# Ternary down projection: 45 of 64 weight slabs kept on chip from gate and up on, 19 made in the last stage, one block of look-ahead less

## The chip, the cores and the metric

The kernel runs on the 8 cores of one Trainium2 chip, each with half of one sequence of the batch. The metric is the device time of the slowest core in microseconds (us).

## The reference, cut to what matters

```python
xn = layernorm(x)                                       # x: [4, 2048, 2048]
s = attention(xn)                                       # 16 heads, one k/v head, out projection, layernorm
gate = bitlinear(xn, w_gate); up = bitlinear(xn, w_up)  # [8192, 2048] each
inter = silu(gate) * up
g = silu(bitlinear(fwht(inter), w_down))                # fwht over 8192, w_down: [2048, 8192]
out = x + s * g
# bitlinear: 8-bit activations by the token's absmax, ternary weights: clip(round(w / mean|w|), -1, 1) * mean|w|
```

The ternary value of a weight needs the mean of |w| over the whole matrix first, so each weight matrix is read twice: once for the sum, once to be made ternary.

## The kernel before, in words

A core has 1024 tokens of its own. Three stages follow one another, and every engine waits for all others between them (`end_stage`, `begin_stage`).

Stage 1 is the attention, with the sums of |w_gate| and |w_up| read beside it. The change touches only where some of its buffers lie.

Stage 2 is gate and up, a loop over 64 blocks `oc` of 128 channels. For each block SP (the sync engine's DMA queue) loads a slab of 128x2048 f32 (1 MB) of w_gate and one of w_up into `wraw`, two blocks ahead. ACT (ScalarE) takes the sign of w minus the threshold (`wsg`), DVE (VectorE) makes the ternary fp8 slab `wt` from it (`tern`), PE (TensorE) does `chain(oc, 0)` into `pg`, `hadamard(oc - 1)` into `pz`, and `chain(oc, 1)` into `pu`. Between them: DVE `gs` (pg times a scale), ACT Silu to `sg`, DVE `yv` (pu times sg), ACT `yhi` and DVE `ylo` (yv as two bf16 numbers), then after the Hadamard product ACT and DVE write `z1st` as two bf16 numbers, and SP stores it to `z1_scr` in HBM.

Beside this the down matrix `WdT` (64 slabs of 1 MB) goes through `wdraw`, three slabs deep, by the list `wd_items(oc)`. In blocks 0 to 29 (below: the first half) ACT sums |w| of 64 slabs, 2 or 3 in a block. In blocks 31 to 62 (the second half) it goes through again, 2 slabs in a block: ACT makes `wdsg`, DVE makes the fp8 slab `wd8s` (L874), SP stores it to `wd_scr` in HBM (L366).

SP, ACT, DVE and PE each run one program, written by hand and strictly in order. In a block SP issues `ldgu(oc + 2)`, then for each down item k the load of item k + 2, which waits until item k - 1 has been used, then the store of block oc - 1. ACT issues `yhi` of the last block, the signs of the next, Silu, `z1st`, then the down items. DVE issues `ylo`, `tern` of the next block, `gs`, `z1st`, the down items, `yv`.

Stage 3 goes over 8 windows `w` of 128 tokens, in 8 groups `g` of 1024 channels. `second(w, g)`: SP loads 512 KB into `z1r` (three buffers), PE does the second Hadamard step into `pzw`, ACT copies it to `z2`, DVE takes its absmax (`zmax`). When all 8 groups of a window are there, `scales(w)`, then `quant(w, g)` on DVE, `transp(w, g)` on PE, ACT's copy to `y2T`, and `down(w, g)`: 32 matmuls of 128x512 with `y2T` and the fp8 slabs `wd8`. At a window's end ACT takes Silu from `pd`, DVE multiplies and adds (`residual`), POOL's queue stores the result. In the loop the work runs two windows ahead of `down`: with `down(w, g)` stand `transp(w + 1, g)` and `second(w + 2, g)`. So two rounds without `down` come first, w = -2 and -1 (below: the lead-in). In them SP also loads the 16 MB of `wd8` back from `wd_scr`, 2 MB behind each `z1r` load (L389).

## Time and profile before

| what | us |
|---|---|
| median of 2 runs | 2744.37 (2709.69 to 2779.04) |
| profiled execution, its own time | 2700.96 |
| its span, slowest core (core 6) | 2699.3 |
| spans of the 8 cores | 2662.3 to 2699.3 |
| PE busy | 2135.0 (79%) |
| DVE busy, ACT busy | 1377.3 (51%), 1367.2 (51%) |
| moved by DMA | 574.99 MB, mean 213 GB/s |

The profile is of one execution on its slowest core. A busy share is a mean over three stages with different limits: what a change is worth has to be read in the stage in which it stands. Stage 2 begins at about 883 us of the span and stage 3 at 2045.5 us.

### The profile page before, as it was taken

The page shows a single profiled execution, that of the slowest core. Times are in us where ns is not written, and L with a number is a line of the kernel's source. Part 1 is how long each engine was busy: PE and PEld are TensorE (multiplying, and loading weights), DVE is VectorE, ACT ScalarE, POOL GpSimd, SP SyncE. Part 2 cuts the span into 40 slices and gives each one's busy share as a digit, 9 for nine tenths or more (in the row PEclk, how much of TensorE's full clock was granted, in tenths as well). Part 3 has the DMA queues.
Part 4 walks back from the last instruction along what each step waited for, and adds up shares of the span by engine and source line. Part 5 has one row for each costly group of instructions (what it writes and reads, how often), then busy time and mean ns, then how long its engine had stood idle before and what let it go on. Part 6 is the DMA issues. An engine that isn't in the chain of part 4 may idle for free.

```text
span 2699.3 us, 34836 instructions; the slowest of 8 cores (2662.3 to 2699.3 us)
## 1 busy us (share of the span) xinstructions
PE 2135.0 (79%) x12290; PEld 1089.9 (40%) x12452; DVE 1377.3 (51%) x1369; ACT 1367.2 (51%) x1365; POOL 56.8 (2%) x109
## 2 busy tenths in 40 slices
PE   1446775788997898797978888888883599999995
PEld 1333333565643343343433333333332455555542
DVE  2764222665633555464647777777771433333320
ACT  2655445798945676666655555555551322222210
POOL 0000000000000000000000000000000000000010
PEclk9656997999999998999989999999995799999997
DMA  8566759877758999999997899999977623333221
GB/s 178 183 211 211 168 157 182 278 231 235 231 152 247 299 294 288 286 285 283 290 274 232 272 287 273 279 271 278 283 241 214 230 81 108 110 110 110 79 62 40
DMA packets 154906, 574.99 MB, mean 213 GB/s; under 512 B 12016, under 2 KB 77680, under 8 KB 100208
## 3 DMA queue, kind: packets, MB, share of 16 engines
q1 hardware_dynamic: 145760, 529.74, 65.0%
q0 software_dynamic: 8976, 43.00, 7.5%
q8 instruction: 104, 1.70, 0.3%
q14 instruction: 66, 0.54, 0.1%
HBM read 523.41 MB, written 67.11 MB: 219 GB/s over the span
## 4 chain that ended last, share of the span: by engine, by line
PE 40%; DMA 19%; DVE 17%; ACT 10%; issue 9%; SPq 3%; DVEq 1%; ACTq 0%; POOL 0%; POOLq 0%
PE pd L429 16%; DMA wdraw<-WdT 7%; DMA wraw<-WuT 5%; DVE wd8s L874 5%; DVE wt L831 4%; PE qp L429 4%; PE pwo L429 4%; PE psS L429 3%; PE pav L429 3%; DMA z1r<-z_scr 3%; ACT wsg L1049 3%; DMA wraw<-WgT 2%; SPq L341 2%; ACT wdsg L1090 2%; PE kvp L429 2%
## 5 line engine op out<-in xcount | busy, mean ns | idle before, releaser
L429 PE MATMUL pu<-iaT,wt 128*128 128x512 bf16 x2007 | 477.7, 396 | 2.3 <-issue 0.2
L429 PE MATMUL pg<-iaT,wt 128*128 128x512 bf16 x2006 | 451.7, 380 | 28.1 <-DVE wt L831 23.7
L429 PE MATMUL pd<-wd,y2T 128*128 128x512 fp8e4 x2048 | 456.4, 380 | 13.4 <-ACT sil L1105 13.0
L831 DVE SCALAR_TENSOR_TENSOR wt<-wraw,thrB,wsg 128x2048 fp8e4<-128x2048 f32 x128 | 296.5, 2349 | 75.9 <-ACT wsg L1049 75.2
L429 PEld LDWEIGHTS pu<-iaT,wt 128*128 128x128 fp8e4 x2048 | 208.4, 102 | 266.8 <-issue 44.6
L429 PEld LDWEIGHTS pg<-iaT,wt 128*128 128x128 fp8e4 x2048 | 200.4, 98 | 269.9 <-issue 31.0
L429 PEld LDWEIGHTS pd<-wd,y2T 128*128 128x128 bf16 x2048 | 198.1, 98 | 246.6 <-issue 21.8
L1021 ACT ACTIVATE attnU<-psS,ksc 128x1024 bf16<-128x1024 f32 x256 | 261.8, 1112 | 59.2 <-PE psS L429 58.4
L1049 ACT ACTIVATE wsg<-wraw,thrB 128x2048 bf16<-128x2048 f32 x128 | 250.7, 1994 | 39.5 <-DMA wraw<-WuT 20.4
L1109 ACT COPY y2T<-pt 128x1024 bf16<-128x1024 bf16 x64 | 64.7, 1011 | 311.9 <-PE pt L614 311.9
L907 DVE TENSOR_REDUCE zmx<-z 128x1 f32<-128x1024 f32 x64 | 78.0, 1219 | 273.1 <-ACT z L1117 273.1
L429 PE MATMUL pav<-vT,attnU 128*128 128x129 bf16 x2048 | 167.3, 224 | 45.8 <-DVE oh L784 45.2
L1073 ACT ACTIVATE sg<-gs 128x1024 f32<-128x1024 f32 x64 | 67.6, 1056 | 257.6 <-DVE gs L860 257.6
L429 PEld LDWEIGHTS pav<-vT,attnU 128*128 128x128 bf16 x2048 | 139.8, 99 | 117.7 <-issue 63.0
L429 PE MATMUL pz<-yhi,sh 128*128 128x512 bf16 x124 | 52.5, 423 | 154.4 <-DVE ylo L838 154.4
L760 DVE TENSOR_REDUCE wabs<-wraw 128x1 f32<-128x2048 f32 x64 | 143.3, 2276 | 53.8 <-DMA wraw<-WgT 53.8
L874 DVE SCALAR_TENSOR_TENSOR wd8s<-wdraw,thrB,wdsg 128x2048 fp8e4<-128x2048 f32 x64 | 147.6, 2348 | 21.2 <-ACT wdsg L1090 21.2
L838 DVE TENSOR_TENSOR ylo<-yv,yhi 128x1024 bf16<-128x1024 f32 x64 | 78.4, 1225 | 156.4 <-ACT yhi L1056 156.4
L429 PE MATMUL psS<-qhT,khT 128*128 128x512 bf16 x461 | 145.5, 389 | 12.9 <-issue 7.6
L845 DVE TENSOR_TENSOR z1st<-pz,z1st 128x1024 bf16<-128x1024 f32 x64 | 78.4, 1225 | 147.6 <-ACT z1st L1062 147.6
L1056 ACT CAST yhi<-yv 128x1024 bf16<-128x1024 f32 x64 | 66.3, 1037 | 147.8 <-DVE yv L881 147.8
L1081 ACT ACTIVATE wdsg<-wdraw 128x2048 bf16<-128x2048 f32 x64 | 122.3, 1911 | 36.5 <-DMA wdraw<-WdT 33.9
(128 smaller groups left out, 2112.3 us busy)
## 6 DMA issues: line engine op xcount, KB each, us to landing
wraw<-WgT SPq DMA_DIRECT2D x128, 1024.0 KB, 13.6
wraw<-WuT SPq DMA_DIRECT2D x128, 1024.0 KB, 12.6
wdraw<-WdT SPq DMA_DIRECT2D x128, 1024.0 KB, 11.5
z_scr<-z1st SPq DMA_DIRECT2D x64, 512.0 KB, 12.3
z1r<-z_scr SPq DMA_DIRECT2D x64, 512.0 KB, 4.0
wd_scr<-wd8s SPq DMA_DIRECT2D x64, 256.0 KB, 5.3
wd<-wd_scr SPq DMA_DIRECT2D x8, 2048.0 KB, 26.3
wq<-WqG POOLq DMA_DIRECT2D x4, 2048.0 KB, 22.9
```

The source lines that it names most:

```text
L429: return tensor.matmul(out, w, x, start=start, stop=stop, skip_group_check=skip)
L760: vector.tensor_reduce(wabs[:, k:k + 1], wraw[:, k % 4, :], AX.X, ALU.add, apply_absolute_value=True).then_inc(m_dve, 1)
L831: vector.scalar_tensor_tensor(wt[:, oc % 2, mi, :, :], wraw[:, sl, :], thrB[:, mi:mi + 1], wsg[:, mi, :], ALU.is_gt, ALU.min, saturate=Fal ...
L838: vector.tensor_sub(ylo[:, oc % 2, :], yv[:], yhi[:, oc % 2, :]).then_inc(y_lo, 1)
L845: vector.tensor_sub(z1st[:, oc % 2, :, 1, :], pzw3, z1st[:, oc % 2, :, 0, :]).then_inc(z_lo, 1)
L874: vector.scalar_tensor_tensor(wd8s[:, j % 2, :], wdraw[:, k % 3, :], thrB[:, 2:3], wdsg[:, j % 2, :], ALU.is_gt, ALU.min, saturate=False). ...
L907: vq.at(vector.tensor_reduce(zmx[:, g:g + 1], z2[:, g, :], AX.X, ALU.max, apply_absolute_value=True))
L1021: scalar.activation(attnU[:, n % 8, :], psS[n % 2][:, :], AF.Exp, scale=ksc[:, n % TA:n % TA + 1]).then_inc(s_exp, 1)
L1049: scalar.activation(wsg[:, mi, :], wraw[:, sl, :], AF.Sign, bias=thrB[:, mi:mi + 1]).then_inc(w_sgn, 1)
L1056: scalar.copy(yhi[:, oc % 2, :], yv[:]).then_inc(y_hi, 1)
L1073: scalar.activation(sg[:, oc % 2, :], gs[:, oc % 2, :], AF.Silu).then_inc(g_silu, 1)
L1081: scalar.activation(wdsg[:, 0, :], wdraw[:, k % 3, :], AF.Abs, accum_out=wdabs[:, k:k + 1]).then_inc(wd_abs, 1)
```

## The change

The down matrix is handled in half slabs (128x1024, 512 KB). Its first pass in the first half sums 128 halves, 4 or 5 in a block. The second pass in stage 2 makes only the halves of 45 slabs (`NRES`), 2 or 3 in a block, and writes them straight into `wd8`, which is now allocated from stage 2 on; `wd_scr`, its stores and its reloads are gone. The places of the other 19 slabs hold stage 2's own buffers. Their 38 halves are loaded, signed and made ternary in stage 3 through `rraw` and `rsg`, two buffers each: one with each group of the two lead-in rounds, and 22 with the groups 0 to 4 of window 0. To find room, `gs`, `sg` and `yv` become one buffer, `yhi` and `ylo` lose their second one, `wsg` is used in halves (`tern` and the signs go by halves of 1024 columns), and `wdraw` has three halves. PE may begin a chain when the first half of its weights is ternary.

In stage 3 the work runs one window ahead of `down` instead of two: groups 0 to 3 of window w carry two `second(w + 1, .)` each, groups 4 to 7 two `transp(w + 1, .)` each.

```diff
         def wd_items(oc):
             if oc < 30:
-                return range(64 * oc // 30, 64 * (oc + 1) // 30)
-            return range(64 + 2 * (oc - 31), 64 + 2 * (oc - 30)) if 31 <= oc < 63 else range(0)
+                return range(128 * oc // 30, 128 * (oc + 1) // 30)
+            n = 2 * NRES
+            return range(128 + n * (oc - 31) // 32, 128 + n * (oc - 30) // 32) if 31 <= oc < 63 else range(0)
+        NREST = 2 * (AC - NRES)
+        def rest_items(w, g):
+            if w < 0:
+                return range(g, g + 1)
+            lo, hi = 16 + (NREST - 16) * g // 5, 16 + (NREST - 16) * (g + 1) // 5
+            return range(lo, hi) if w == 0 and g < 5 else range(0)
...
# SP, stage 2
             def ldwd(k):
                 if k >= 3:
-                    if k - 3 < 64:
+                    if k - 3 < 128:
                         sync.wait_ge(wd_abs, k - 2)
...
                 for k in wd_items(oc):
-                    if k >= 64:
-                        j = k - 64
-                        sync.wait_ge(wd_q, j + 1)
-                        sync.dma_start(out=wd_scr[:, j, :], in_=wd8s[:, j % 2, :]).then_inc(st_wd[j % 2], 16)
-                    if k + 2 < 128:
+                    if k + 2 < 128 + 2 * NRES:
                         ldwd(k + 2)
# SP, stage 3
-            for m in range(NW * NG):
-                ldz1(m)
-                if 2 <= m < 2 + NG:
-                    g = m - 2
-                    sync.dma_start(out=wd8[:, g * QG:(g + 1) * QG, :], in_=wd_scr[:, g * QG:(g + 1) * QG, :]
-                                   ).then_inc(ld_wd8[g], 16)
+            def ldrest(r):
+                if r >= 2:
+                    sync.wait_ge(r_q, r - 1)
+                sync.dma_start(out=rraw[:, r % 2, :], in_=WdT[NRES + r // 2][:, (r % 2) * 1024:(r % 2 + 1) * 1024]
+                               ).then_inc(ld_r[r % 2], 16)
...
+            m = NG
+            for g in range(5):
+                for k in range(2):
+                    if m < 2 * NG:
+                        ldz1(m)
+                        m += 1
+                for r in rest_items(0, g):
+                    if r + 2 < NREST:
+                        ldrest(r + 2)
# PE, stage 3
             def down(w, g):
...
+                    if w == 0 and q >= NRES:
+                        tensor.wait_ge(r_q, 2 * (q - NRES) + 2)
...
-            for w in range(-2, NW):
+            for g in range(NG):
+                second(0, g)
+            for g in range(NG):
+                transp(0, g)
+            for w in range(NW):
                 for g in range(NG):
-                    if w >= 0:
-                        down(w, g)
-                    if 0 <= w + 1 < NW:
-                        transp(w + 1, g)
-                    if w + 2 < NW:
-                        second(w + 2, g)
+                    down(w, g)
+                    if w + 1 < NW:
+                        for k in range(2):
+                            if g < 4:
+                                second(w + 1, 2 * g + k)
+                            else:
+                                transp(w + 1, 2 * (g - 4) + k)
# DVE, stage 2
             def tern(oc):
...
+                    for hf in range(2):
+                        vector.wait_ge(w_sgn, 4 * oc + 2 * mi + hf + 1)
+                        vector.scalar_tensor_tensor(wt[:, oc % 2, mi, 8 * hf:8 * hf + 8, :],
+                                                    wraw[:, sl, hf * 1024:(hf + 1) * 1024], thrB[:, mi:mi + 1],
+                                                    wsg[:, hf, :], ALU.is_gt, ALU.min, saturate=False).then_inc(w_q, 1)
# ACT, stage 3; DVE's rest(r) waits for r_sgn and makes wd8 from rraw and rsg
+            def rest(r):
+                scalar.wait_ge(ld_r[r % 2], 16 * (r // 2 + 1))
+                if r >= 2:
+                    scalar.wait_ge(r_q, r - 1)
+                scalar.activation(rsg[:, r % 2, :], rraw[:, r % 2, :], AF.Sign, bias=thrB[:, 2:3]).then_inc(r_sgn, 1)
...
+                    if w + 1 < NW:
+                        for k in range(2):
+                            if g < 4:
+                                z2_evict(w + 1, 2 * g + k)
+                            else:
+                                t_evict(w + 1, 2 * (g - 4) + k)
+                    for r in rest_items(w, g):
+                        rest(r)
```

DVE in the second half of stage 2, one block of the loop before:

```order
L838 TENSOR_TENSOR ylo<-yv,yhi 128x1024
L831 SCALAR_TENSOR_TENSOR wt<-wraw,thrB,wsg 128x2048 x2
L860 TENSOR_TENSOR gs<-pg,aivB 128x1024
L845 TENSOR_TENSOR z1st<-pz,z1st 128x8x128
L874 SCALAR_TENSOR_TENSOR wd8s<-wdraw,thrB,wdsg 128x2048 x2
L881 TENSOR_TENSOR yv<-pu,sg 128x1024
```

And after (`wd` is the tile wd8 that stays on chip):

```order
L890 TENSOR_TENSOR ylo<-gs,yhi 128x1024
L882 SCALAR_TENSOR_TENSOR wt<-wraw,thrB,wsg 128x1024 x4
L911 TENSOR_TENSOR gs<-pg,aivB 128x1024
L897 TENSOR_TENSOR z1st<-pz,z1st 128x8x128
L923 SCALAR_TENSOR_TENSOR wd<-wdraw,thrB,wdsg 128x1024 x3
L928 TENSOR_TENSOR gs<-pu,gs 128x1024
```

The order in the block is the same; two slabs of the down matrix have become two or three halves, and each slab of gate and up two halves.

SP in the first half of stage 2, one block before:

```order
L341 DMA wraw<-WgT 128x2048
L341 DMA wraw<-WuT 128x2048
L349 DMA wdraw<-WdT 128x2048 x2
L353 DMA z_scr<-z1st 128x8x256
L341 DMA wraw<-WgT 128x2048
```

And after:

```order
L362 DMA wraw<-WgT 128x2048
L362 DMA wraw<-WuT 128x2048
L371 DMA wdraw<-WdT 128x1024 x4
L376 DMA z_scr<-z1st 128x8x256
L362 DMA wraw<-WgT 128x2048
```

Four gated issues stand now between the gate and up loads and the store, where two stood.

ACT in stage 3, from the last lead-in group to the end of window 0, after (`rsg` is the sign of a half that is made in stage 3):

```order
L1186 COPY y2T<-pt 128x1024
L1174 ACTIVATE rsg<-rraw,thrB 128x1024
L1182 COPY z<-pzw 128x512 x4
L1174 ACTIVATE rsg<-rraw,thrB 128x1024 x4
L1182 COPY z<-pzw 128x512 x4
L1174 ACTIVATE rsg<-rraw,thrB 128x1024 x4
L1182 COPY z<-pzw 128x512 x4
L1174 ACTIVATE rsg<-rraw,thrB 128x1024 x5
L1182 COPY z<-pzw 128x512 x4
L1174 ACTIVATE rsg<-rraw,thrB 128x1024 x4
L1186 COPY y2T<-pt 128x1024 x2
L1174 ACTIVATE rsg<-rraw,thrB 128x1024 x5
```

Before, ACT had at this place, from the first lead-in round on, only copies:

```order
L1117 COPY z<-pzw 128x512 x16
L1109 COPY y2T<-pt 128x1024
L1117 COPY z<-pzw 128x512 x2
L1109 COPY y2T<-pt 128x1024
L1117 COPY z<-pzw 128x512 x2
```

The copies that free PE's `pzw` now stand behind the signs of the group before.

## Rows read from the trace of the kernel before

**Rows 1.** Busy time in four stretches: us; PE, PEld, DVE, ACT, POOL; PEclk, DMA share, GB/s

```profile
1154.60:1409.50 254.90, 221.21 (x982) 98.62 (x1001) 141.56 (x92) 161.87 (x137) 0.00 (x0) 0.94 1.00 286
1429.00:1997.00 568.00, 470.65 (x2009) 204.75 (x2049) 417.95 (x240) 317.22 (x211) 0.00 (x0) 0.95 0.93 276
2045.50:2139.70 94.20, 30.84 (x321) 27.78 (x322) 29.90 (x37) 24.51 (x38) 2.15 (x4) 0.58 0.90 288
2204.60:2669.60 465.00, 451.35 (x2839) 233.26 (x2835) 157.81 (x229) 107.36 (x159) 45.20 (x84) 1.00 0.31 91
```

**Rows 2.** Timeline of SP, first half: start, us, engine, line, operation, out<-in, count

```profile
1154.62 0.39 SPq L353 DMA_DIRECT2D z_scr<-z1st  x1
...
1174.79 9.81 SPq L349 DMA_DIRECT2D wdraw<-WdT  x2
...
1409.45 0.38 SPq L353 DMA_DIRECT2D z_scr<-z1st  x1
```

**Rows 3.** Timeline of ACT, first half, with the idle time before and its releaser

```profile
1197.18 1.91 ACT L1081 ACTIVATE wdsg<-wdraw 128x2048 bf16<-128x2048 f32 x1
...
1199.27 1.91 ACT L1081 ACTIVATE wdsg<-wdraw 128x2048 bf16<-128x2048 f32 x1
...
1201.18 1.03 ACT L1056 CAST yhi<-yv 128x1024 bf16<-128x1024 f32 x1
...
1394.99 1.91 ACT L1081 ACTIVATE wdsg<-wdraw 128x2048 bf16<-128x2048 f32 x1 [9.00 <-DMA wdraw<-WdT]
```

**Rows 4.** Timeline of DVE and ACT, one block of the second half

```profile
1717.51 1.21 DVE L881 TENSOR_TENSOR yv<-pu,sg 128x1024 f32<-128x1024 f32 x1
...
1720.08 1.23 DVE L838 TENSOR_TENSOR ylo<-yv,yhi 128x1024 bf16<-128x1024 f32 x1 [1.36 <-ACT yhi L1056]
...
1721.99 4.61 DVE L831 SCALAR_TENSOR_TENSOR wt<-wraw,thrB,wsg 128x2048 fp8e4<-128x2048 f32 x2 [0.68 <-ACT wsg L1049]
...
1726.52 1.22 DVE L860 TENSOR_TENSOR gs<-pg,aivB 128x1024 f32<-128x1024 f32 x1
...
1729.74 3.89 ACT L1090 ACTIVATE wdsg<-wdraw,thrB 128x2048 bf16<-128x2048 f32 x2
1730.01 1.23 DVE L845 TENSOR_TENSOR z1st<-pz,z1st 128x1024 bf16<-128x1024 f32 x1 [2.27 <-ACT z1st L1062]
...
1731.91 4.61 DVE L874 SCALAR_TENSOR_TENSOR wd8s<-wdraw,thrB,wdsg 128x2048 fp8e4<-128x2048 f32 x2 [0.68 <-ACT wdsg L1090]
...
1736.44 1.22 DVE L881 TENSOR_TENSOR yv<-pu,sg 128x1024 f32<-128x1024 f32 x1
```

**Rows 5.** Costliest groups: line, engine, operation, count | busy us, mean ns | idle before

```profile
L1073 ACT ACTIVATE sg<-gs 128x1024 f32<-128x1024 f32 x64 | 67.6, 1056 | 257.6 <-DVE gs L860 257.6
```

**Rows 6.** DMA from 2210 to 2680 us: queue (packets, MB, share); issues, us to landing

```profile
q1 hardware_dynamic: 5328, 19.40, 13.3%
...
z1r<-z_scr SPq DMA_DIRECT2D x37, 512.0 KB, 3.7
```

**Rows 7.** Timeline of stage 3's lead-in, before

```profile
2045.57 1.28 SPq L382 DMA_DIRECT2D z1r<-z_scr  x3
...
2103.55 1.86 PE L429 MATMUL pzw<-sh,z1r 128*128 128x128 bf16 x16 [6.54 <-DMA z1r<-z_scr]
...
2139.70 7.07 PE L429 MATMUL pd<-wd,y2T 128*128 128x512 fp8e4 x32
```

**Rows 8.** Timeline of stage 3's windows: the first Silu of a window, PE behind it

```profile
2204.64 1.27 ACT L1105 ACTIVATE sil<-pd,s2md 128x512 f32<-128x512 f32 x2 [5.87 <-PE pd L429]
...
2208.80 6.42 PE L429 MATMUL pd<-wd,y2T 128*128 128x512 fp8e4 x29 [1.30 <-ACT sil L1105]
...
2546.92 1.26 ACT L1105 ACTIVATE sil<-pd,s2md 128x512 f32<-128x512 f32 x2 [5.92 <-PE pd L429]
...
2609.07 1.26 ACT L1105 ACTIVATE sil<-pd,s2md 128x512 f32<-128x512 f32 x2 [6.01 <-PE pd L429]
2669.60 1.26 ACT L1105 ACTIVATE sil<-pd,s2md 128x512 f32<-128x512 f32 x2 [55.90 <-PE pd L429]
```

More of the change, by code:

```diff
@@ L577, in hadamard @@
                     cols = slice(ns * 512, (ns + 1) * 512)
[L578 to L579 removed]
+                    mm(pz[:, cols], sh128[:], yhi[:, cols], True, False)
+                    t = mm(pz[:, cols], sh128[:], ylo[:, cols], False, True)
                 t.then_inc(h_mm, 1)
@@ new lines, in rest, with z2_evict @@
+            def rest(r):
+                scalar.wait_ge(ld_r[r % 2], 16 * (r // 2 + 1))
+                if r >= 2:
+                    scalar.wait_ge(r_q, r - 1)
+                scalar.activation(rsg[:, r % 2, :], rraw[:, r % 2, :], AF.Sign, bias=thrB[:, 2:3]).then_inc(r_sgn, 1)
+            def z2_evict(w, g):
+                m = w * NG + g
+                if w:
+                    scalar.wait_ge(z_q, m - NG + 1)
+                for hb in range(2):
+                    scalar.wait_ge(z2_mm, 2 * m + hb + 1)
+                    scalar.copy(z2[:, g, hb * 512:(hb + 1) * 512], pzw[hb][:, :]).then_inc(z2_ev, 1)
```

262 lines of the change are left out of this document (150 added, 112 removed).

## The prediction

> **What bounds the kernel now.** The page's busy shares give no bound (PE 79%), so I read the table by stretch first, then in each stretch the timeline of the engine that ends its loop.
>
> First half of gate and up: DMA is busy all the time, at 286 GB/s [rows 1]. From one store of `z1st` to the one 15 blocks later it takes 254.8 us, 16.99 a block [rows 2]. A block moves two slabs of gate and up, 2.13 slabs of the down matrix (1.049 MB each) and 0.52 MB of `z1st`: 4.86 MB, at 286 GB/s 17.0 us. So this half is DMA bound. ACT's waits show where it bites: it sat 9.00 us for a down slab late in this half [rows 3].
>
> Second half: DMA is busy 0.93, yet the block has a fixed length of 18.93 us, from `yv` to `yv` [rows 4], and DVE's row in it has no wait for DMA. This is a loop of DVE and ACT. The reader should see each of its steps in rows 4: `ylo`, two slabs of `tern` in 4.61 us, `gs`, a wait for ACT's Silu and `z1st`, two down slabs in 4.61 us, then `yv`. PE is late here because `ylo` is.
>
> Stage 3: a lead-in of 94.1 us, from 2045.57 to 2139.70 [rows 7], in which DMA is busy 0.90 and PE's clock is granted at 0.58 [rows 1]: the `z1r` loads come late behind 2 MB reloads of `wd8`, and the last group's PE waited 6.54 us for its load. Then eight windows in which PE is busy 451 of 465 us [rows 1]: 64.9 for window 0 (to the Silu at 2204.64), 68.5 each for windows 1 to 5 (342.28 over 5), 62.2 for window 6, 60.5 for window 7 [rows 8]. Here PE is the bound.
>
> **The change part by part.** A: the second half's loop. A slab is 2.26 us on DVE when two run back to back (4.61 less one, 2.35), and a DVE operation on 1024 f32 is 1.22 [rows 4]. A half slab of `tern` or down has the same 1024 elements, and half of 2.35 is 1.18, so I take 1.28 alone and 1.20 in a row. ACT's sign of a half I take at 1.06, as its Silu on 1024 [rows 5]. Counted from `yv` at 0: `ylo` begins at 2.57 and is over at 3.7. The first half's sign is then ready, so the wait of 0.68 before `tern` goes, and `tern`'s four halves run from 3.7 to about 8.6 (0.1 to 0.2 lost where ACT waits for one of its two half buffers). `gs` begins at 8.6 instead of 9.01 (1726.52 less 1717.51). Silu, `z1st` on ACT and on DVE follow unchanged, the last at 12.1 instead of 12.50. The down halves begin at 13.2, where the slabs began at 14.40. Three halves take 3.7, two 2.4, so `yv` comes at 16.97 or 15.6. 26 blocks have three and 6 have two (90 halves over 32 blocks): mean 16.7 against 18.93, **-2.2 a block, -70 us** over 32. What is late next is not PE (64 matmuls of 512 columns and the Hadamard product, 14.7) and not DMA (4.10 MB a block, 14.3 at 286 GB/s). Bounds: only the work taken off DVE, 0.59 of a slab at 2.26, is -43; down to PE's 14.7 it would be -135. The stores and reloads of `wd_scr` cost no DVE time and are hidden in this half; they are part of DMA's 0.93.
>
> B: the first half. The bytes stay, so 17.0 us a block stays the floor. ACT's loop gets longer: a sum of a slab is 2.09 us from start to start (1199.27 less 1197.18), of a half about 1.24 (1.06 and the readout of 0.18), and 4.27 halves are 5.3 instead of 4.5. From rows 4 the part ahead of the sums is 12.2 less 0.4, and `yhi` begins 1.4 after `yv`: 15.7 us, still under 17.0. But `wdraw` holds 1.5 MB instead of 3, and SP's loads of items k + 3 to k + 5 now each wait for a sum that is made in the same block; before only one did, and SP sat 9.81 us over two issues at it [rows 2]. Queued behind it are the store and the next gate and up slabs, for which `sign` waits two blocks later (some 20 us, enough). The last halves of a block are asked for 1.2 to 2.4 us before ACT wants them and land 3.7 us after the issue at best [rows 6]. This wait of 1.3 us fits just into the 1.3 between 15.7 and 17.0. Blocks with five halves, and DMA's uneven rate, find no reserve. I take 0.5 us a block: **+14 us**. Bounds: 0, and +111 where each block waits a whole landing of 3.7 (30 blocks).
>
> That smaller pieces cost DMA nothing in themselves: 5328 packets of `z1r` (4 KB rows, as the halves have) moved 19.40 MB in 13.3% of 16 engines' 470 us, 19.4 GB/s an engine; 16 engines would do 310 [rows 6], more than the 286 in use.
>
> The Trainium skill ("DMA: Bandwidth & Descriptors", section Bandwidth, Measured) says otherwise: transfers should be batched to 1 MiB or more to reach three quarters of the peak. If the down halves moved at three quarters of the rate of full slabs, 2.24 MB a block would take 10.4 us instead of 7.8, an estimate of +78 for B in place of +14. Rows 6 speak against it as long as several transfers are in flight.
>
> C: the lead-in. The reloads go; 16 halves come (8.4 MB instead of 16.8, beside 4.2 MB of `z1r`), and `second(1, .)` moves out. The new limit is a ring of two: a load lands 3.7 us after its issue [rows 6], 4 to 5 beside `z1r`, then 1.06 of sign, 1.28 of ternary, some 0.5 of hand-overs, then the next issue into that buffer. That is 7 us for two, 3.5 each. The first half lands at 11 us, behind three `z1r` and one other; the first round ends at about 39, and 8 halves, `scales` and the first `quant` later, at 64, `down(0, 0)` begins. **-30 us**. Bounds: -44 (all bytes at 288 GB/s and one landing), 0 (the first round at the pace of the loads before, 58 us from 2045.57 to 2103.55 over 8, so 7.3 each).
>
> D: window 0 carries 22 more halves. Two are always loaded, the others come at the ring's pace: 4 halves take 10.4 us and 5 take 15. And they stand in line with what PE needs: ACT's copies of `second(1, 2g)` stand behind the signs of group g - 1, and on SP the `z1r` loads stand behind `ldrest`, which waits for DVE's last half but one. So in groups 1 to 3: 5.8 us until `z1r` lands (two issues, the half before it, 3.7), 9.4 until both copies are done, then the halves: 19.8 us with 4, 24.4 with 5, where PE needs 8.25. Group 0 ends at 22, groups 1 to 4 at 42, 66, 91 (DVE has `scales` and two `quant` more) and 107; `down(0, 5)` to `(0, 7)` wait for `quant` behind the halves, and window 0 ends at 119 instead of 64.9: **+54 us**. `down` itself waits little for the halves, since slabs 45 to 63 come last. Bounds: 0 where DMA runs ahead, +90 where a landing takes 7.3 us, as in the lead-in before, so 5.4 an item and 20 halves.
>
> E: the other windows. Window 6 now carries `second` too and there are six full windows: 6 x 68.5 against 5 x 68.5 and 62.2, +6.3. Two `second` in a row meet two ACT copies in a row, 1.4 us a window, and at the window's end PE has a transpose instead of a Hadamard step to cover Silu (its waits of 1.30 and 0.69 grow by 0.5): 1.9 x 6 = 11. **+18 us**. `transp` four groups later costs nothing: from `second`'s end 5.3 to 7.7 us to the first `quant`, under a `down` of 6.83. Bounds: +6, +30.
>
> Sum: -70 + 14 - 30 + 54 + 18 = -14. On the profiled execution's 2700.96 us (span 2699.3 and 1.7 around it) that is **2687 us**. The median shown, 2744.37, is 1.6% above that execution and the lower run 0.3%; I stay with the profiled one. The forecast is within 2%, which is about what a measurement of this kernel can tell.
>
> **The rivals.** R1, faster: stage 3 takes the halves without a stall, as the change intends. Then C is -44, D about 0 to +15 and E +6 to +18, the sum -70 + 14 - 44 + 8 + 12 = -80: 2621. For it: DMA is busy only 0.31 in the windows [rows 1], ACT and DVE a third. Against it: a ring of two at 3.5 us an item, 4.4 items a group, against 8.25 us of PE; and the `z1r` loads behind it. It decides when a half costs less than about 2 us.
>
> R2, slower: the first half starves. Each block ends with SP blocked in front of a nearly empty queue and ACT waiting a full landing: B is +111 instead of +14, the sum +83: 2784. For it: DMA is at 1.00 with no reserve, ACT waited 9.00 us already with slabs that were asked for a block ahead [rows 3], and half the buffer. Against it: gate and up slabs are still two blocks ahead, and a landing of 3.7 leaves only 1.3 uncovered. It passes 2% slower from 2.8 us lost a block on. The Trainium skill's rule above would come to +50, just short of that point.
>
> R3: the second half doesn't shrink as counted, because its DVE loop gains only the work removed (-43) and ACT's ping-pong over two half buffers eats the rest: sum +13, 2714, still within 2%.
>
> **How the numbers follow.** Forecast 0.50, R3 0.14, R1 0.23, R2 0.13. The forecast alone is 2655 to 2725 (A by 12, D by 20, B by 15). The range 2615 to 2775 takes in the forecast, R3, a little over half of R1 and about half of R2, and leaves under 2 in 10 out. Faster by over 2% (below 2647): most of R1 and a little of the forecast, 0.24. Slower by over 2% (above 2755): most of R2, 0.12. Within: 0.64.
>
> **What would show each step.** A: `gs` to `gs` of 16.7 us in the second half, a wait under 0.1 before `tern`, DMA near 250 GB/s. B: stores of `z1st` 17.5 us apart, DMA 0.97, ACT waiting about 1 us for `wdraw` in most blocks. C: the first `down` 64 us after the first `z1r` issue, `rsg` starts 3.5 us apart. D: the first window's Silu 119 us after its first `down`, with ACT's `rsg` waiting for `rraw` and PE's `pzw` for `z1r`. E: later windows of 70.4 us. I am wrong if `rsg` starts come under 2 us apart in window 0, or if the first half's blocks pass 19 us.

## The result, and the profile after

The changed kernel is slower: a median of 2859.17 us against 2712.05, ratio 1.0355 (95% interval [1.0317, 1.0392]). Both medians hold executions in which the cores of a die had a lower granted clock and took longer; this ratio, and every ratio and median below, leaves those out (here 2802.20 against 2707.06). The forecast was 2687 us, a change within 2%, and the range ended at 2775. The profiled execution has a span of 2803.9 us on its slowest core against 2699.3 before, so 104.6 us have to be found in it.

I cut each run at the same events: the first and last sum of a down half (first half of stage 2), the first and last sign of its second pass (second half), the first `z1r` issue, the first `down`, and the first and last Silu of stage 3. Means over the 8 cores, us:

| stretch | before | after | difference | predicted |
|---|---|---|---|---|
| first half, first to last sum | 485.2 | 581.4 | +96 | +14 |
| second half, first to last sign | 589.8 | 535.7 | -54 | -70 |
| lead-in, to the first `down` | 92.6 | 63.9 | -29 | -30 |
| window 0, to its Silu | 65.0 | 136.6 | +72 | +54 |
| first to last Silu | 468.3 | 493.2 | +25 | +18 |

They add up to +110; the whole spans differ by 105.4 in the mean of the cores, 104.6 between the slowest ones. Most of the miss is the first row. The windows view of after, in the stretches that answer to [rows 1] (us; PE, PEld, DVE, ACT, POOL; PEclk, DMA share, GB/s):

```profile
1120.36:1500.58 380.22, 296.76 (x1241) 126.69 (x1242) 182.59 (x153) 226.10 (x289) 0.00 (x0) 0.90 0.81 239
1550.00:1997.00 447.00, 387.43 (x1743) 170.47 (x1742) 335.37 (x279) 268.07 (x254) 0.00 (x0) 0.98 0.80 236
2084.50:2147.40 62.90, 21.72 (x192) 18.31 (x193) 38.48 (x44) 31.21 (x38) 0.00 (x0) 0.55 0.62 194
2286.80:2775.00 488.20, 464.34 (x2958) 241.64 (x2955) 166.47 (x236) 117.68 (x175) 44.90 (x84) 0.99 0.31 94
```

DMA fell from 1.00 to 0.81 in the first half [rows 1]: the bytes are the same, so something else than DMA now sets the pace. The timeline of SP, ACT and DVE in one block of it (start, us, engine, line, operation, count, idle before and its releaser), with the first and the last store of 29 blocks:

```profile
920.36 0.39 SPq L376 DMA_DIRECT2D z_scr<-z1st  x1
...
1191.04 1.06 ACT L1153 ACTIVATE wdsg<-wdraw 128x1024 bf16<-128x1024 f32 x1
...
1192.26 2.89 SPq L371 DMA_DIRECT2D wdraw<-WdT  x3
1192.28 1.06 ACT L1153 ACTIVATE wdsg<-wdraw 128x1024 bf16<-128x1024 f32 x1
...
1193.52 1.06 ACT L1153 ACTIVATE wdsg<-wdraw 128x1024 bf16<-128x1024 f32 x1
...
1195.24 0.39 SPq L376 DMA_DIRECT2D z_scr<-z1st  x1
1195.71 1.48 SPq L362 DMA_DIRECT2D wraw<-WgT  x1
1197.29 0.65 SPq L362 DMA_DIRECT2D wraw<-WuT  x1
...
1200.16 1.06 ACT L1153 ACTIVATE wdsg<-wdraw 128x1024 bf16<-128x1024 f32 x1 [5.49 <-DMA wdraw<-WdT]
1201.22 1.03 ACT L1130 CAST yhi<-gs 128x1024 bf16<-128x1024 f32 x1
1201.38 14.39 SPq L371 DMA_DIRECT2D wdraw<-WdT  x4
...
1202.42 1.23 DVE L890 TENSOR_TENSOR ylo<-gs,yhi 128x1024 bf16<-128x1024 f32 x1 [8.64 <-ACT yhi L1130]
...
1500.58 0.38 SPq L376 DMA_DIRECT2D z_scr<-z1st  x1
```

29 blocks in 580.2 us are 20.0 a block against 16.99 [rows 2]; the mean over the cores, from the first store to the thirtieth, is 19.7 against 16.6. This block sums four halves. SP could ask for the fourth only when the first, at 1191.04, was summed: the issue is at 1192.26, and ACT could use it at 1200.16, 7.9 us later. Two more halves, the store and both 1 MB loads were issued right behind it. `yhi` stands behind this sum on ACT, DVE's `ylo` waited 8.64 us for `yhi`, and the rest of the block follows. SP sat 14.39 us over four gated issues (9.81 over two before).

This is so in every block: on this core each of the first 30 has such a wait, of 2.4 us or more. Two lines of the page (the chain that ended last by line; median us to landing) and the groups of instructions from 910 to 1390 us, with the landings of `wdraw` there: the chain spent 13% of the span on `wdraw`, and in these 24 blocks ACT waited 104.9 us for it, 4.4 a block.

```profile
PE pd L473 14%; DMA wdraw<-WdT 13%; DVE wt L882 5%; PE qp L473 4%; ACT wsg L1123 4%; PE pwo L473 4%; PE psS L473 4%; PE pav L473 3%; DVE gs L911 2%; DMA rraw<-WdT 2%; PE kvp L473 2%; PE pzw L473 2%; ACT z1st L1136 2%; ACT wdsg L1153 2%; DMA xt<-x_own 1%
...
wdraw<-WdT SPq DMA_DIRECT2D x218, 512.0 KB, 6.8
```

```profile
L1123 ACT ACTIVATE wsg<-wraw,thrB 128x1024 bf16<-128x1024 f32 x98 | 109.8, 1144 | 16.3 <-DVE wt L882 15.2
L1153 ACT ACTIVATE wdsg<-wdraw 128x1024 bf16<-128x1024 f32 x102 | 107.8, 1057 | 108.8 <-DMA wdraw<-WdT 104.9 <-ACT wdsg L1153 0.4
...
DMA to landing us min/median/max: 4.5/7.2/15.0
```

The first of these rows is the signs of gate and up: they never wait for a load of `wraw`.

The second half, one block as in [rows 4]:

```profile
1763.24 2.47 DVE L923 SCALAR_TENSOR_TENSOR wd<-wdraw,thrB,wdsg 128x1024 fp8e4<-128x1024 f32 x2
1765.12 1.15 ACT L1162 ACTIVATE wdsg<-wdraw,thrB 128x1024 bf16<-128x1024 f32 x1 [1.11 <-DMA wdraw<-WdT]
...
1766.37 1.28 DVE L923 SCALAR_TENSOR_TENSOR wd<-wdraw,thrB,wdsg 128x1024 fp8e4<-128x1024 f32 x1 [0.66 <-ACT wdsg L1162]
1767.57 1.22 DVE L928 TENSOR_TENSOR gs<-pu,gs 128x1024 f32<-128x1024 f32 x1
...
1771.29 5.11 DVE L882 SCALAR_TENSOR_TENSOR wt<-wraw,thrB,wsg 128x1024 fp8e4<-128x1024 f32 x4
1776.31 1.22 DVE L911 TENSOR_TENSOR gs<-pg,aivB 128x1024 f32<-128x1024 f32 x1
...
1780.89 3.91 DVE L923 SCALAR_TENSOR_TENSOR wd<-wdraw,thrB,wdsg 128x1024 fp8e4<-128x1024 f32 x3
1784.71 1.22 DVE L928 TENSOR_TENSOR gs<-pu,gs 128x1024 f32<-128x1024 f32 x1
```

17.14 us from `yv` (now written into `gs`) to `yv`, where 18.93 stood; the mean over 30 blocks is 17.35. Where the third half comes late, ACT waits for it (here 1.11) and DVE behind ACT.

Stage 3, as in [rows 7, 8]: the lead-in, window 0, and the first Silu of two later windows.

```profile
2084.53 1.28 SPq L400 DMA_DIRECT2D z1r<-z_scr  x3
...
2147.43 9.35 PE L473 MATMUL pd<-wd,y2T 128*128 128x512 fp8e4 x32
...
2152.34 0.86 SPq L400 DMA_DIRECT2D z1r<-z_scr  x2
...
2160.30 3.70 PE L473 MATMUL pzw<-sh,z1r 128*128 128x128 bf16 x32 [3.52 <-DMA z1r<-z_scr]
...
2170.95 1.15 ACT L1174 ACTIVATE rsg<-rraw,thrB 128x1024 bf16<-128x1024 f32 x1 [4.19 <-DMA rraw<-WdT]
...
2176.46 0.86 SPq L400 DMA_DIRECT2D z1r<-z_scr  x2
...
2183.42 3.30 PE L473 MATMUL pzw<-sh,z1r 128*128 128x128 bf16 x32 [11.62 <-DMA z1r<-z_scr]
...
2286.79 1.27 ACT L1195 ACTIVATE sil<-pd,s2md 128x512 f32<-128x512 f32 x2 [8.03 <-PE pd L473]
2357.84 1.27 ACT L1195 ACTIVATE sil<-pd,s2md 128x512 f32<-128x512 f32 x2 [5.54 <-PE pd L473]
```

The lead-in took 62.9 us on this core. In window 0 PE had both `z1r` halves 8.0 us after their issue at 2152.34, then 7.0 after the issue at 2176.46, where 5.8 was reckoned, and the second pair was asked for 24.1 us after the first, behind four `rraw` loads. The window after that takes 71.05 us; the mean of the six full windows, over the cores, is 71.8.

### The profile page after: what moved, and what is told of

Same layout as the page of the kernel before. It is cut to its first block, busy times and chain, and to the rows that moved or that the text cites. A ratio compares the mean times of both kernels' runs of the same rounds, so it can differ in the third digit from the quotient of the medians.

```text
span 2803.9 us, 36100 instructions; the slowest of 8 cores (2770.1 to 2803.9 us)
## 1 busy us (share of the span) xinstructions
PE 2184.9 (78%) x12452; PEld 1099.3 (39%) x12452; DVE 1403.5 (50%) x1561; ACT 1439.7 (51%) x1685; POOL 57.0 (2%) x109
## 4 chain that ended last, share of the span: by engine, by line
PE 36%; DMA 20%; DVE 16%; ACT 13%; issue 12%; SPq 1%; another core or an unknown queue 1%; ACTq 1%; DVEq 0%; POOL 0%; POOLq 0%
PE pd L473 14%; DMA wdraw<-WdT 13%; DVE wt L882 5%; PE qp L473 4%; ACT wsg L1123 4%; PE pwo L473 4%; PE psS L473 4%; PE pav L473 3%; DVE gs L911 2%; DMA rraw<-WdT 2%; PE kvp L473 2%; PE pzw L473 2%; ACT z1st L1136 2%; ACT wdsg L1153 2%; DMA xt<-x_own 1%
## 5 line engine op out<-in xcount | busy, mean ns | idle before, releaser
L473 PE MATMUL pu<-iaT,wt 128*128 128x512 bf16 x2048 | 485.6, 398 | 0.0
L473 PE MATMUL pd<-wd,y2T 128*128 128x512 fp8e4 x2048 | 466.1, 386 | 14.4 <-ACT sil L1195 13.4
L882 DVE SCALAR_TENSOR_TENSOR wt<-wraw,thrB,wsg 128x1024 fp8e4<-128x1024 f32 x256 | 317.4, 1280 | 22.6 <-ACT wsg L1123 14.6
L1123 ACT ACTIVATE wsg<-wraw,thrB 128x1024 bf16<-128x1024 f32 x256 | 286.4, 1143 | 56.8 <-DVE wt L882 37.9
L890 DVE TENSOR_TENSOR ylo<-gs,yhi 128x1024 bf16<-128x1024 f32 x64 | 78.4, 1225 | 274.9 <-ACT yhi L1130 274.9
L1153 ACT ACTIVATE wdsg<-wdraw 128x1024 bf16<-128x1024 f32 x128 | 135.3, 1057 | 139.5 <-DMA wdraw<-WdT 134.6
L473 PEld LDWEIGHTS pav<-vT,attnU 128*128 128x128 bf16 x2048 | 139.5, 99 | 118.0 <-issue 63.4
L1182 ACT COPY z<-pzw 128x512 f32<-128x512 f32 x128 | 69.4, 586 | 220.7 <-PE pzw L473 220.6
L473 PE MATMUL psS<-qhT,khT 128*128 128x512 bf16 x512 | 156.5, 388 | 5.0 <-ACT attnU L1093 2.3
L1145 ACT ACTIVATE gs<-gs 128x1024 f32<-128x1024 f32 x64 | 67.6, 1056 | 166.6 <-DVE gs L911 166.6
L473 PE MATMUL pzw<-sh,z1r 128*128 128x128 bf16 x1024 | 80.0, 239 | 75.8 <-DMA z1r<-z_scr 54.4
## 6 DMA issues: line engine op xcount, KB each, us to landing
wraw<-WuT SPq DMA_DIRECT2D x128, 1024.0 KB, 10.6
```

The source lines that it names most:

```text
L473: return tensor.matmul(out, w, x, start=start, stop=stop, skip_group_check=skip)
L882: vector.scalar_tensor_tensor(wt[:, oc % 2, mi, 8 * hf:8 * hf + 8, :], wraw[:, sl, hf * 1024:(hf + 1) * 1024], thrB[:, mi:mi + 1], wsg[:, ...
L890: vector.tensor_sub(ylo[:], gs[:], yhi[:]).then_inc(y_lo, 1)
L1123: scalar.activation(wsg[:, hf, :], wraw[:, sl, hf * 1024:(hf + 1) * 1024], AF.Sign, bias=thrB[:, mi:mi + 1]).then_inc(w_sgn, 1)
L1145: scalar.activation(gs[:], gs[:], AF.Silu).then_inc(g_silu, 1)
L1153: scalar.activation(wdsg[:, 0, :], wdraw[:, k % 3, :], AF.Abs, accum_out=wdabs[:, k:k + 1]).then_inc(wd_abs, 1)
```

## The experiments

The theories for the first half (+96): T1, the last halves of a block are asked for too late, and a landing under load is longer than ACT's reserve, since the ring holds three halves where a block uses four or five; T2, SP blocked over the down loads delays the gate and up loads and the store; T3, transfers of 512 KB cost DMA more than those of 1 MB. For window 0 (+72): T4, the halves made there and the `z1r` loads queued with them; T5, the new order of the work itself.

**One more half in the ring.** `wdraw` holds four halves, and with each item SP asks for the one three further on instead of two; a slab less (44) stays on chip, for room.

```diff
-        NSL, NRES = 128, 45
+        NSL, NRES = 128, 44
...
-        wdraw = sbt("wdraw", [128, 3, 1024], F32, ph)
+        wdraw = sbt("wdraw", [128, 4, 1024], F32, ph)
...
-                if k >= 3:
+                if k >= 4:
...
-                    if k + 2 < 128 + 2 * NRES:
-                        ldwd(k + 2)
+                    if k + 3 < 128 + 2 * NRES:
+                        ldwd(k + 3)
```

> The changed kernel with four half buffers for the down matrix in gate and up instead of three, so that three halves are asked for ahead; the room comes from one slab less kept on chip (44, and 40 halves made in the last stage). SP's waits stand where they stood. T1 (late landing: in a block of four halves the fourth is asked for only after the block's first sum, and lands some 7 us later under load): the first half's block falls from 20.0 to about 17.3 us, ACT's wait for the down halves from 135 us to under 40, the time from the changed kernel's 2804 to about 2725. T2 (SP stands blocked in its down loads, so that gate and up are asked for too late): nothing changes, 20.0 a block. T3 (pieces of 512 KB cost DMA more in themselves): nothing changes either.

Measured: ratio 1.0247 [1.0177, 1.0318], median 2752.78. First half 513.6 us (after: 581.4), 17.4 a block, second half 523.3 (535.7). ACT waited 58.8 us for `wdraw` from 910 to 1390, and DMA is back at 0.96:

```profile
910.00:1390.00 480.00, 419.31 (x1832) 182.62 (x1830) 258.91 (x215) 326.43 (x420) 0.00 (x0) 0.95 0.96 274
...
1209.06 1.06 ACT L1153 ACTIVATE wdsg<-wdraw 128x1024 bf16<-128x1024 f32 x1 [1.09 <-DMA wdraw<-WdT]
```

The size of the pieces is what it was, and SP still issues in the same order; two thirds of the +96 went. That speaks for T1, though this run and after's profile may be of two chips, which can differ (see the last section). The second half gained 12 as well.

**The down loads on another queue.** POOL's queue issues them, so that SP is never blocked.

```diff
# SP, stage 2: no ldwd
# POOL, stage 2
+            for k in range(128 + 2 * NRES):
+                ldwd(k)
```

> The changed kernel with the down loads of gate and up issued from POOL's queue, still three half buffers. SP never waits for a sum. T1 (late landing): the block stays at 19 to 20 us, since the fourth half is still asked for after the block's first sum. T2 (SP blocked): the block falls to 17.0 to 17.5 us. T3 (small pieces): 20.

Measured: one run, 3002.74 us; first half 680.4, second 538.1, a block of the first half 23.2. A landing took longer there (median 9.3 us from 910 to 1390), and ACT waited 139.5 us. The granted clock from 910 to 1390 was 0.75 to 0.76 on the cores of one die and 0.84 to 0.87 on those of the other, and the blocks are as long on both (22.9 to 23.3 and 23.2 to 23.5), so it isn't the clock. SP was free and it got worse. By itself that is no clean refutation of T2, since the queue changed with it; the row above of the changed kernel is: its signs of gate and up wait for no load.

**The halves alone.** The kernel before, whose sums alone go by halves, with three half buffers; the second pass and stage 3 are as before.

```diff
-                return range(64 * oc // 30, 64 * (oc + 1) // 30)
+                return range(128 * oc // 30, 128 * (oc + 1) // 30)
...
-                sync.dma_start(out=wdraw[:, k % 3, :], in_=WdT[k % 64]).then_inc(ld_wd[k % 3], 16)
+                if k < 128:
+                    sync.dma_start(out=wdraw[:, k % 3, 0:1024], in_=WdT[k // 2][:, (k % 2) * 1024:(k % 2 + 1) * 1024]
+                                   ).then_inc(ld_wd[k % 3], 16)
+                else:
+                    sync.dma_start(out=wdraw[:, k % 3, :], in_=WdT[k - 128]).then_inc(ld_wd[k % 3], 16)
```

> The kernel before with one part of the change alone: the sums of the down matrix by half slabs, three buffers of a half; the second pass and the last stage as before. T1 and T2: the first half's block goes from 17.0 to 20.0 us, the second half stays at 18.9, the whole is 90 us slower than before (ratio 1.033). If the loss in the first half came from another part (single gs, yhi, ylo buffers, signs by halves), the block stays at 17 to 17.5 and the ratio at 1.00.

Measured: ratio 1.0373 [1.0330, 1.0417], two executions of 2793.62 and 2804.83 us. First half 591.5, second 589.5, lead-in 89.4, window 0 64.9, windows 467.7. This one part makes a loss as large as the whole change, and leaves the rest untouched. The merged buffers and half-size `tern` of the change aren't needed for it. The pieces and the ring shrank together here, so this doesn't part T1 from T3.

```profile
910.00:1390.00 480.00, 378.00 (x1594) 161.65 (x1595) 221.71 (x141) 266.48 (x313) 0.00 (x0) 0.91 0.80 237
```

**No competing loads.** After, but gate and up slabs are loaded for the first two blocks alone.

```diff
-                if oc + 2 < AC:
-                    ldgu(oc + 2)
```

> The changed kernel without the loads of gate and up in stage 2 from block 2 on (old slabs are used again, so gate and up are wrong). DMA carries 2.8 MB a block instead of 4.9. T1 with a landing that is long because other transfers share the engines: a down half lands in under 4.5 us instead of 6.8, ACT waits 1 to 1.5 us a block for it, the first half's block is 16.5 to 17.3 us. T1 with a landing that is long by itself: still over 6 us and 19 a block. T2: 15.7, PE's and ACT's own loop.

Measured: one run, 2746.63 us; first half 535.0, 18.2 a block. With DMA busy 0.51 a landing still took 5.8 us in the median, and ACT waited 2.65 us where it waited 5.49:

```profile
910.00:1390.00 480.00, 410.55 (x1777) 177.66 (x1775) 253.65 (x212) 316.89 (x407) 0.00 (x0) 0.94 0.51 151
```

```profile
1201.99 1.06 ACT L1152 ACTIVATE wdsg<-wdraw 128x1024 bf16<-128x1024 f32 x1 [2.65 <-DMA wdraw<-WdT]
```

So of the 3.1 us a block (19.7 against 16.6) half goes with the gate and up loads, which made the landing longer, and half stays even on a half idle DMA. I had expected 16.5 to 17.3 a block: a landing of 3.7 is not had even then.

**The order of stage 3 alone.** The kernel before, with after's loops for stage 3 and no halves in them.

```diff
-            for w in range(-2, NW):
-                for g in range(NG):
-                    if w >= 0:
-                        down(w, g)
...
+            for w in range(NW):
+                for g in range(NG):
+                    down(w, g)
...
```

> The kernel before with only the last stage's order changed: one window of look-ahead, second steps by twos in groups 0 to 3, transposes by twos in groups 4 to 7; the down slabs are still all made in stage 2 and reloaded. T4 (the loss of the last stage is the 22 halves in window 0, the new order costs little): windows 71 us each as in the changed kernel, window 0 at 67 to 71 instead of 139, the lead-in some 80 us. The whole within 15 us of before (before's span 2699.3: 2690 to 2715). T5 (the new order itself makes window 0 long, through PE's slow clock and the doubled second steps): window 0 over 90.

Measured: one run, 2727.99 us, beside 2731.34, 2739.66 and 2755.09 for the kernel before on the same chip. Lead-in 73.6 us (before 92.6), window 0 68.5 (65.0), first to last Silu 493.0 (468.3). The order costs the whole +25 of the later windows, but only 3.5 of window 0's 72: for window 0, T5 falls and T4 is left. The first half, which this edit doesn't touch, was 501.4.

**`z1r` ahead of the halves.** Three `z1r` loads of window 1 are issued before the rest of the lead-in's `rraw` loads.

```diff
+            for m in range(NG, NG + 3):
+                ldz1(m)
             for g in range(NG):
                 for r in rest_items(-1, g):
                     ldrest(NG + r + 2)
-            m = NG
+            m = NG + 3
```

> The changed kernel with SP's order in the last stage changed: the z1r loads for window 1 are issued one group and more ahead of need, in front of the loads of the halves, not behind them. T4a (PE's second steps in window 0 wait for z1r loads that stand behind ldrest on SP, some 7 us in each of groups 0 to 3): window 0 falls from 139 to about 112 us. T4b (the two-deep ring of the halves alone sets the pace): at most 10 us less, the sum of 20 loads at 3.5 us and the copies being the floor.

Measured: one run, 2815.8 us; window 0 108.2 instead of 136.6, the lead-in 64.4, the first half 578.9. The second half, which the edit doesn't touch, was 561.3 (after 535.7), at a granted clock of 0.92 to 0.93 on one die where after had 0.97 to 0.98; the windows took 491 to 494 us on six cores and 521 and 526 on two at 0.91 to 0.92. So only the stretches are compared here, not the whole. At 2175 us PE's next `pzw` starts with no wait for `z1r`:

```profile
2175.31 1.06 PE L475 MATMUL pzw<-sh,z1r 128*128 128x128 bf16 x16
...
2177.09 2.39 ACT L1176 ACTIVATE rsg<-rraw,thrB 128x1024 bf16<-128x1024 f32 x2 [5.75 <-DMA rraw<-WdT]
```

Of D's +72, 28 was `z1r` queued behind gated loads of halves on SP; 3.5 is the order; some 40 is left over, which I put down to the halves at the ring's pace, with an ACT wait of 5.75 for `rraw` now in the open.

**All 38 halves in the lead-in**, none in window 0.

```diff
-                return range(g, g + 1)
-            lo, hi = 16 + (NREST - 16) * g // 5, 16 + (NREST - 16) * (g + 1) // 5
-            return range(lo, hi) if w == 0 and g < 5 else range(0)
+                return range(19 * g // 8, 19 * (g + 1) // 8)
+            return range(0)
...
```

> The changed kernel with all 38 halves in the two lead-in rounds, 19 in each, and none in window 0. If each half costs the pace of the two-deep ring wherever it stands (3.3 to 3.5 us), the lead-in goes from 63 to 130 to 140 us and window 0 from 139 to 71: the sum 202 becomes 201 to 211. If the stalls in window 0 come to much more than the ring's pace (the z1r loads behind ldrest, PE, ACT and DVE in line), the sum falls to 185 or less.

Measured: one execution of 2840.32 us. Lead-in 128.4, window 0 77.1, together 205.5 against 200.5 after. 22 more halves in the lead-in cost 64.5 us there, 2.9 each, and gave back 59.5 in window 0, 2.7 each. Thus `down` of window 0 hides next to nothing of them; of the orders run here only `z1r` first (172.6 together) helps.

**Two sums of a block moved ahead of its Silu**, the ring still three halves.

```diff
+                for k in early(oc):                    # the first two of wd_items(oc), for oc < 30
+                    wd_act(k)
                 scalar.wait_ge(g_ev, oc + 1)
                 scalar.activation(gs[:], gs[:], AF.Silu)
...
-                for k in wd_items(oc):
+                for k in late(oc):
+                    wd_act(k)
```

> The changed kernel with its three half buffers, but ACT takes the first two sums of a block in front of Silu, where it waits for DVE anyway, and the others behind z1st as before. The fourth half is then asked for some 5 us ahead of its use. T1 (late landing): the first half's block falls from 20.0 to 17.0 to 17.6 us, ACT's wait for down halves in it from 135 us to under 40, the whole by about 75 us (ratio to before 1.010). T3 (small pieces cost DMA more) or too few buffers for DMA's rate as such: 19 to 20 a block.

Measured: ratio 1.0258 [1.0147, 1.0369], median 2809.36; first half 558.5, only 23 less. The wait moved: the third half is now issued at 1111.70 right behind both 1 MB loads, and used at 1128.50.

```profile
1109.90 0.64 SPq L368 DMA_DIRECT2D wraw<-WgT  x1
...
1110.63 0.97 SPq L368 DMA_DIRECT2D wraw<-WuT  x1
...
1111.70 18.35 SPq L377 DMA_DIRECT2D wdraw<-WdT  x4
...
1128.50 1.06 ACT L1149 ACTIVATE wdsg<-wdraw 128x1024 bf16<-128x1024 f32 x1 [7.79 <-DMA wdraw<-WdT]
```

Here a landing is 10.6 us in the median, and ACT waited 155.2 us from 910 to 1390, 50 more than after, though the blocks are shorter. T1's size, a landing, depends on what it is queued with on either side.

**Six halves in the ring**, 40 slabs kept; run on two chips, the second that of the two runs below. SP asks five items ahead.

```diff
-        NSL, NRES = 128, 45
+        NSL, NRES = 128, 40
...
-                if k >= 3:
+                if k >= 6:
...
```

> The changed kernel with six half buffers for the down matrix in gate and up (the 3 MB that the kernel before had), room made by keeping 40 slabs on chip, so that 48 halves are made in the last stage, 32 of them in window 0. T1 (late landing): the stretch of the sums, 485 us in the kernel before, 581 in the changed one and 514 with four buffers (means of the 8 cores), comes back to 480 to 500. T3 (pieces of 512 KB are slower for DMA in themselves): it stays at 510 or above. The second half falls to some 510 us (2.5 halves a block). Window 0 grows by 10 halves of 3.5 us, from 139 to about 175.

> The changed kernel with six half buffers again, beside the kernel before on the same chip. T1 alone: its sums' stretch is within 8 us of the kernel before's here (the 24 us more were the chip). T1 and T3: 15 to 30 us more.

Measured: ratio 1.0138 [1.0027, 1.0248] and median 2762.91 on the first chip, one run of 2752.43 on the second. First half 509.0 and 508.4, second 512.4 in both; window 0 168.8 and 170.0, since 48 halves instead of 38 are made in stage 3. On the second, ACT's waits for `wdraw` came to 0.9 us from 910 to 1390, with a landing of 15.6 us in the median, so nearly all of it covered:

```profile
910.00:1390.00 480.00, 412.81 (x1826) 178.77 (x1825) 258.59 (x215) 322.35 (x415) 0.00 (x0) 0.97 0.99 268
```

**The kernel before once more, and with each down load as two of 512 KB**, both on the second run's chip. The slab buffers and the sums stay whole in both.

```diff
-                sync.dma_start(out=wdraw[:, k % 3, :], in_=WdT[k % 64]).then_inc(ld_wd[k % 3], 16)
+                for hf in range(2):
+                    c = slice(hf * 1024, (hf + 1) * 1024)
+                    sync.dma_start(out=wdraw[:, k % 3, c], in_=WdT[k % 64][:, c]).then_inc(ld_wd[k % 3], 16)
```

> The kernel before, unchanged, for its stage times on the same chip as the next three. The sums' stretch (mean of the 8 cores) was 485 us on one chip and, in the kernel with only the last stage's order changed, 501 on another. Whichever it is here is the mark for the others.

> The kernel before with one thing changed: each load of a down slab is issued as two DMAs of 512 KB into the same buffer, one after the other; sums, signs, buffers and what is asked for ahead are as before. T3 (pieces of 512 KB with rows of 4 KB are slower for DMA in themselves, which would explain the 24 us that six half buffers did not give back): the sums' stretch is 15 to 30 us longer than in the kernel before on this chip, at a DMA share of 0.99 and a lower rate. Without T3: within 5 us of it, ratio 1.00.

Measured: the kernel before, one run, has a first half of 506.1 us there (485.2 in its first profile), the other stretches within 0.5. The six-half ring has 508.4 beside it, with DMA at 0.99 or more on every core: with the ring deep enough, the first half is back at DMA's pace. But the split loads gave 1.0179 [1.0141, 1.0217], first half 535.4 (+29), second 604.9 (+15). On the slowest core of each:

```profile
910.00:1390.00 480.00, 399.93 (x1784) 174.65 (x1782) 244.76 (x156) 284.62 (x240) 0.00 (x0) 0.94 1.01 260
```

```profile
910.00:1390.00 480.00, 409.50 (x1849) 180.28 (x1847) 253.66 (x162) 294.16 (x248) 0.00 (x0) 0.95 1.01 270
```

The first line is the split loads, the second the kernel before. The mean over the cores is 266 GB/s against 281, and 277 for the six-half ring. So T3 isn't nothing. Its size is less sure than one profile of each makes it look (29 us with split loads, 2 in the six-half ring). The kernel before's profile here was 10.9 us above the mean of its twelve other runs on this chip, and that of the split loads 20 us above the mean of its four, by the mean over the cores. By all runs the split loads are 39 us slower than the kernel before, and the six-half ring 30 (its one run here) and 34 (three on the other chip). Less what the other stretches differ by, that leaves for the first half some 20 us with split loads and 11 to 16 in the ring (an estimate from these figures). Whether the split loads cost more, and why, is not settled.

**All repairs together.** Four halves in the ring, 44 slabs, two sums ahead of Silu, one half of the second pass ahead of Silu on ACT and ahead of `z1st` on DVE, `z1r` first; then the same with five halves and 42 slabs; then the first again with the sums at the block's end.

> The changed kernel with all mends together: four half buffers and 44 slabs kept, two sums in front of Silu, in the second half one down half on ACT in front of Silu and on DVE between gs and z1st (where DVE waits 2.2 us), and the z1r loads first in the last stage. By T1 and T4a: first half's block 17.0 us (DMA bound), second half's 15.7 to 16.3 instead of 17.35, window 0 about 115. Sum against the changed kernel's 2804: -85 -40 -25, so about 2655, ratio to before 0.98. If the first half's block stays over 17.6 or window 0 over 130, T1 or T4a is incomplete.

> The version with all mends (two sums in front of Silu, one down half of the second pass earlier, z1r loads first in the last stage), with five half buffers and 42 slabs kept on chip instead of four and 44. T1: the sums' stretch falls from 529 us (mean of the cores with four buffers) to 495 to 510, the second half from 485 to some 475, window 0 grows from 118 to about 125 by four more halves. In all 15 to 30 us below that version, ratio to before about 0.965.

> The version with four half buffers, 44 slabs, z1r loads first and the earlier down half in the second pass, but with all sums behind z1st as in the changed kernel. Taking two sums in front of Silu gave 581 to 558 us with three buffers, but 514 to 529 with four, where ACT then waited 8 us for a half that SP issues behind gate and up. So here the sums' stretch should be 510 to 518 instead of 529, all else equal: the whole 10 to 15 us below that version, ratio to before about 0.968.

Measured:

| | ratio to before | median us | first half | second half | lead-in | window 0 |
|---|---|---|---|---|---|---|
| four halves, sums early | 0.9724 [0.9647, 0.9801] | 2664.76 | 529.1 | 485.3 | 65.3 | 115.6 |
| five halves, sums early | 0.9889 [0.9831, 0.9946] | 2693.22 | 537.6 | 479.1 | 65.0 | 130.9 |
| four halves, sums late | 0.9893 [0.9865, 0.9921] | 2688.17 | 521.9 | 484.0 | 64.9 | 115.1 |

All three are faster than the kernel before that ran beside them, the first by 2 to 3.5%, the others by about 1%, where the changed kernel is 3.5% slower. The gain is in the second half: 485 against 589.8, where after has 535.7 and four halves alone 523.3. There the early half fills a part of the time in which DVE waited: in the first of the three it waits 1.03 us for ACT's `z1st` instead of 2.22. The first half did not come down to the 17.0 us a block of the expectation, nor under its mark of 17.6: 17.8, 18.3 and 17.7 (17.2 in the run of stage 3's order alone, on the chip of the first). By that mark T1 is incomplete; T3's share fits there, but nothing here shows that it is all. The fifth half buffer did not help the first half as expected (495 to 510): a landing grew to 16.9 us in the median, and ACT waited 105.3 us. The three ran on three chips, whose kernel before had medians of 2739.66, 2738.07 and 2719.08, so the ratios are not to be ranked closely; that early sums are worth something is not shown (529.1 against 521.9 in their own stretch).

## Why the prediction was wrong, by its steps

**B failed: +14 predicted, +96 measured.** The failed step is "The last halves of a block are asked for 1.2 to 2.4 us before ACT wants them and land 3.7 us after the issue at best [rows 6]. This wait of 1.3 us fits just into the 1.3 between 15.7 and 17.0." The place and the mechanism were right: a late half at the block's end, with ACT waiting for it. The term that was mis-sized is the landing, and with it the wait of 1.3 us. The duration came from stage 3's windows, where DMA is busy 0.31 [rows 6], and was used where DMA is at 1.00 [rows 1]. Under load the median landing is 7.2 us, and ACT waits 4.4 a block. With the forecast's 15.7 for ACT's own work that makes 20.1, and 20.0 was measured. Taking the gate and up loads away left half of the 3.1 us a block; a fourth half took two thirds of the +96, and a sixth all but 2 us by the profile beside it, all but 11 to 16 by all runs. The loss of the first half wasn't the same on every chip: 78 us where both forms of the first half ran once each (501.4 and 578.9), about 100 where the halves alone ran beside the kernel before.

The loss is in the place of rival R2, which was priced at +111 and given 0.13, but not by its sum. R2 adds a whole landing of 3.7 to DMA's 17.0; measured is a wait of 4.4 out of 7.2 on top of ACT's 15.7. That the totals are near is luck. What kept R2's chance low was "a landing of 3.7 leaves only 1.3 uncovered", which rests on the same number. The trace of before held a warning: ACT's 9.00 us wait for a slab that was asked for a block ahead [rows 3], and 1 MB landings that took 16.0 us in the median from 910 to 1390:

```profile
DMA to landing us min/median/max: 7.3/16.0/20.0
```

The rule of the Trainium skill ("DMA: Bandwidth & Descriptors", section Bandwidth, Measured) on batching to 1 MiB was an estimate of +78 for B. As a mechanism it doesn't carry the loss: in the changed kernel DMA was at 0.81 to 0.85, so its rate wasn't the limit, and six 512 KB buffers gave back most of the time. Where DMA was full, loads of 512 KB did lose rate, which the prediction's "smaller pieces cost DMA nothing in themselves" had denied, but 1% (277 against 281 GB/s) to 5% (266), where the estimate took a quarter.

**A: -70 predicted, -54 measured.** The loop is the one written down; a block is 17.35 instead of 16.7. What was left out is the wait for the third half (1.11 us on ACT in the block shown). With four halves in the ring the block is 16.8, and the stretch is 66.5 shorter than before (two of these us are two halves less). The half sign took 1.15 where 1.06 was taken, which DVE's 1.28 covers. R3's -43 did not come.

**C: -30 predicted, -29 measured**, 63.9 to the first `down` where 64 was reckoned. `rsg` starts are 3.6 us apart in the first round (2094.13 to 2119.11 us, 7 steps; forecast 3.5). The order alone took 19 of the 29.

**D: +54 predicted, +72 measured.** The queue was reckoned right: `z1r` behind gated loads of halves, and copies behind signs. The size was off for the same reason as in B: a `z1r` pair took 8.0 and 7.0 us from issue to use, and PE's second pair of groups began 36.0 us after the first `down`, where 27.8 (22 and 5.8) was reckoned. The halves of groups 0 to 4 were done 28.5, 51.0, 80.6, 106.4 and 125.8 us after the first `down`, where 22, 42, 66, 91 and 107 were reckoned, so some us were lost in nearly every group. R1's condition, a half under 2 us, was missed: 2.7 to 2.9 us a half wherever they stood.

**E: +18 predicted, +25 measured**, 71.8 a window in the mean of six against 70.4; the order alone gives the same (71.8 and 493.0 in all).

Of the 124 us between the forecast's -14 and the table's +110, B makes 82, D 18, A 16, E 7 and C 1.

## What to carry to other kernels

Price a load by a landing of the same stretch, with the same loads issued around it, never by the median of a quiet stage: here 3.7 became 7.2 and, in other orders of issue and deeper rings, 10.6 and 16.9 us. When a buffer is cut into smaller items, count the ring in items that one block uses, not in bytes or in buffers: three halves for a block that uses four or five left 4.4 us of a landing of 7.2 in the open in each block, while six cost room elsewhere (window 0 at 169 us instead of 137). On an in-order queue, put the load that the bounding engine waits for ahead of the gated ones: that gave 28 us in window 0.
